# An audio tower on one core: a list of steps for each engine, and x read with six tokens to a partition

## What was changed

The one shared plan becomes five lists, one for each engine, so that two engines can have the same steps in different orders. The lists hold the same steps as before, and new ones, X0 to X3, on VectorE.

x is loaded so that partition p holds the tokens 6 p to 6 p + 5, 1536 bytes in one piece, into a new buffer `x_raw[g]` in which the batches lie one behind the other. X (the new function `lay`) copies it by VectorE into `x_in[g]` with the batches side by side, in two halves of three token slots, once all of the pair's loads have landed. Tile c now holds the tokens 6 p + c, so T0's copies out of PSUM write with a step of six elements to put the tokens back in order; each half of the copy touches all tokens, and so the first matmul of T1 waits for both.

SyncE's queue loads both batches of x's pair 1 directly behind pair 0's, ScalarE's queue no longer has a part of pair 1. Pairs 2 and 3 are loaded in one transfer of 125 partitions for each batch.

```diff
+        x_raw = [sb(f"x_raw{i}", [TOK, PAIR, NT, D]) for i in range(NG)]
...
-        plan = """
-            T0.0 S0.0 S0.8 T0.1 T0.2 T1.0 T0.3 T1.1 S0.5 T0.4 T1.2 T2.0 S0.1 T0.5 T1.3 S0.2 T0.6 T1.4 T0.7
-            T2.1 T3.0 S0.3 S0.4 T0.8 T1.5 A0.0 T2.2 T1.6 A0.1 T1.7 T2.3 T3.1 A0.2 S0.10 T1.8 T2.4 A0.3 S0.6
-            A0.4 T3.2 A0.5 T2.5 T2.6 T3.3 A0.6 T3.4 T2.7 A0.7 A0.8 S0.11 T2.8 A0.9 T3.5 A0.10 T3.6 A0.11
-            T3.7 A0.12 A0.13 A1.0 S0.12 S0.13 T3.8 A1.1 A1.2 A1.3 gate0.0 in0.0 gate0.1 A1.4 gate0.2 gate0.3
...
-            in0.11 A2.0 gate0.15 in0.12 A2.1 out0.11 in0.13 out0.12 gate1.0 gate1.1 A2.2 out0.13 in0.14 A2.3
-            gate1.2 in0.15 out0.14 gate1.3 A2.4 out0.15 A2.5 F0.0 F0.1 in1.0 in1.1 gate1.4 F0.2 out1.0
...
-            out1.10 gate1.15 A3.2 out1.11 in1.12 A3.3 gate2.0 in1.13 out1.12 gate2.1 A3.4 out1.13 A3.5
-            in1.14 in1.15 out1.14 gate2.2 gate2.3 in2.0 A3.6 out1.15 gate2.4 in2.1 F1.0 F1.1 gate2.5 A3.7
...
+        plan = {
+            "tensor": """
+                T0.0 T0.1 S0.8 T1.0 T0.2 S0.1 T0.3 S0.2 T0.4 T1.1 T2.0 S0.4 T0.5 T1.2 T2.1 T3.0 T2.2 T1.3 A0.0 A0.1
+                T3.1 A0.2 T1.4 A0.3 T3.2 A0.4 T1.5 A0.5 T2.3 T3.3 T2.4 T3.4 A0.8 A0.9 T2.5 A0.12 T3.5 A0.13 A1.0
+                A1.1 A1.2 in0.0 A1.3 in0.1 out0.0 in0.2 out0.1 A1.4 out0.2 A1.5 in0.3 in0.4 out0.3 in0.5 out0.4
...
+                A1.12 out0.11 in0.13 A1.13 out0.12 A2.0 out0.13 A2.1 in0.14 A2.2 in0.15 out0.14 A2.3 out0.15 in1.0
+                A2.4 F0.1 out1.0 A2.5 in1.1 in1.2 out1.1 in1.3 out1.2 in1.4 out1.3 in1.5 out1.4 in1.6 A2.8 out1.5
...
+                A3.0 out1.12 A3.1 in1.13 A3.2 in1.14 out1.13 A3.3 out1.14 in1.15 A3.4 out1.15 A3.5 in2.0 F1.1 in2.1
...
+            "scalar": """
+                S0.0 T0.1 T0.2 T0.3 T0.4 T1.1 T0.5 T1.2 T0.6 T2.1 T2.2 A0.0 T1.3 A0.1 T3.1 A0.2 A0.3 T1.4 T3.2 A0.4
+                T1.5 T2.3 A0.5 T3.3 T1.6 A0.8 T2.4 T3.4 A0.10 T2.5 A0.12 T3.5 T2.6 A1.0 A1.1 A1.2 in0.0 A1.3 in0.1
...
+                A1.12 in0.13 A2.0 A2.1 in0.14 A2.2 in0.15 A2.3 F0.0 in1.0 A2.4 F0.2 in1.1 in1.2 A2.5 in1.3 in1.4
+                in1.5 in1.6 A2.8 in1.7 in1.8 in1.9 A2.10 in1.10 in1.11 A2.12 in1.12 A3.0 A3.1 in1.13 A3.2 in1.14
+                A3.3 in1.15 A3.4 F1.0 in2.0 A3.5 in2.1 F1.2 in2.2 in2.3 in2.4 A3.8 in2.5 in2.6 in2.7 A3.10 in2.8
...
+            "vector": """
+                X0.0 T0.0 X1.0 S0.3 T1.0 S0.8 T0.2 S0.1 X2.0 S0.2 T0.4 X3.0 S0.5 S0.4 T2.0 T0.6 T0.7 S0.6 T1.2 T0.8
+                T3.0 T2.2 A0.2 T1.4 A0.3 T3.2 A0.5 T1.6 A0.6 T2.4 A0.7 T1.7 T3.4 A0.9 A0.10 T1.8 A0.11 T2.6 A0.13
+                T2.7 gate0.0 A1.2 gate0.1 gate0.2 T2.8 gate0.3 A1.3 gate0.4 T3.6 gate0.5 gate0.6 T3.7 A1.5 gate0.7
...
+            "gpsimd": """
+                T0.7 S0.10 S0.11 S0.12 S0.13 A0.6 T1.7 F0.0 T2.7 T3.7 A1.6 F0.3 F1.0 A2.6 A3.6 F1.3 F2.0 F2.3 F3.0
+                F3.3""",
+            "sync": """
+                A0.12 A1.12 F0.5 A2.12 F1.5 A3.12 F2.5 F3.5""",
+        }
...
-            src = x[PAIR * g + b].rearrange("(c p) d -> p c d", p=TOK)
-            for p in (slice(0, SPLIT), slice(SPLIT, TOK)):
-                eng.dma_start(x_in[g][p, :, b, :], src[p]).then_inc(x_in_ready[g], 16)
+        def load_x(eng, g, b, cuts=(0, SPLIT, TOK)):
+            src = x[PAIR * g + b].rearrange("(p c) d -> p c d", c=NT)
+            for p0, p1 in zip(cuts, cuts[1:]):
+                eng.dma_start(x_raw[g][p0:p1, b], src[p0:p1]).then_inc(x_in_ready[g], 32 // (len(cuts) - 1))
...
             load_x(sp, 0, 0)
+            for b in range(PAIR):
+                load_x(sp, 1, b)
...
-            load_x(sp, 1, 1)
...
             for g in (2, 3):
                 for b in range(PAIR):
-                    load_x(sp, g, b)
+                    load_x(sp, g, b, (0, TOK))
...
-            load_x(act, 1, 0)
...
+            def lay(g, _):
+                dve.wait_ge(x_in_ready[g], 32 * PAIR)
+                for h in range(2):
+                    cs = slice(NR * h, NR * (h + 1))
+                    nc.vector.tensor_copy(x_in[g][:, cs], x_raw[g][:, :, cs].rearrange("p b c d -> p c b d"))\
+                        .then_inc(x_laid.sem, 1)
...
-                        nc.vector.tensor_copy(buf_a[g][:, halves[h]], banks_of(g)[h][:, 0:HT]).then_inc(xt_ready.sem, 1)
+                        nc.vector.tensor_copy(buf_a[g][:, 0:T].rearrange("q (p c) -> q c p", c=NT)[:, NR * h:NR * (h + 1)],
+                                              banks_of(g)[h][:, 0:HT].rearrange("q (c p) -> q c p", p=TOK))\
+                            .then_inc(xt_ready.sem, 1)
...
-                    pe.wait_ge(x_in_ready[g], 32 * PAIR)
...
+                        if c % NR == 0:
+                            pe.wait_ge(x_laid.sem, x_laid.after(g, c // NR + 1))
...
-                        pe.wait_ge(ready.sem, ready.after(g, h + 1))
+                        pe.wait_ge(ready.sem, ready.after(g, 2 if s == 1 else h + 1))
```

More of the change, by code:

```diff
@@ L191, in audio_tower @@
         x_in_ready = [sem(f"x_in_ready{i}") for i in range(NG)]
+        x_laid = signal("x_laid", 2)
         x_turned = signal("x_turned", 2)
```

52 lines of the change are left out of this document (25 added, 27 removed).

## The program it belongs to

```
out = x
for i in 0, 1:  out = tanh(out @ W_in[i] + b_in[i])
out = |core| * out * out
for i in 1, 0:  out = tanh(out @ W_out[i] + b_out[i])
h = conv(out)                       # 15 taps over tokens, stride 2: 750 -> 375 tokens
x1 = layernorm(h)
h = h + relu(causal(x1 Wq' (x1 Wk')')) / row_count @ (x1 Wv') @ Wo'      # masked logits are 0
x2 = layernorm(h)
g = the two best of x2 @ gate_w + gate_b, softmax over these two          # 16 experts
y = x2 + sum over the two experts e of g[e] * (relu(x2 @ w1[e] + b1[e]) @ w2[e] + b2[e])
out = h + layernorm(y) * gamma + beta                                     # (8, 375, 64)
```

## Where the time went without the edit

| | |
|---|---|
| median of 3 runs | 227.31 us |
| the profiled execution | 228.51 us, its span 226.5 us |
| TensorE busy | 185.6 us (82%) |
| VectorE busy | 110.4 us (49%) |
| ScalarE busy | 94.7 us (42%) |
| GpSimd busy | 36.2 us (16%) |
| chain that ended last, by engine | PE 59%, DVE 12%, issue 12%, ACT 8% |
| costliest groups | L922 59.0 us, L931 54.5 us (TensorE), L448 54.6 us (ScalarE), L757 34.7 us (VectorE) |

### Its profile

How to read it: one execution, slowest core, us unless ns; L and a number is a source line. 1 busy time by engine, 2 the same in 40 slices (tenths; PEclk the granted TensorE clock), 3 DMA queues, 4 the chain that set the end, 5 groups by cost and what they waited for, 6 DMA issues and landing times.

```text
span 226.5 us, 2793 instructions
## 1 busy us (share of the span) xinstructions
PE 185.6 (82%) x932; PEld 88.1 (39%) x932; DVE 110.4 (49%) x279; ACT 94.7 (42%) x222; POOL 36.2 (16%) x50
## 2 busy tenths in 40 slices
...
GB/s 125 123 148 129 103 141 89 0 4 0 0 3 99 244 206 0 3 0 51 215 251 37 1 34 10 112 251 184 0 5 38 67 241 234 7 35 0 0 0 34
DMA packets 23584, 18.26 MB, mean 81 GB/s; under 512 B 14834, under 2 KB 19892, under 8 KB 23569
## 3 DMA queue, kind: packets, MB, share of 16 engines
...
q0 software_dynamic: 240, 0.38, 1.1%
q10 hardware_dynamic: 2117, 0.52, 1.0%
...
HBM read 17.12 MB, written 0.96 MB: 80 GB/s over the span
## 4 chain that ended last, share of the span: by engine, by line
PE 59%; DVE 12%; issue 12%; ACT 8%; DMA 3%; ACTq 2%; POOL 1%; POOLq 1%; DVEq 0%
PE z L922 18%; PE y L931 15%; PE z L825 4%; PE a L866 3%; PE z L808 3%; DMA x_in<-in_x_dram 3%; PE a L857 3%; ACT hid L448 2%; PE a L896 2%; PE z L814 2%; PE a L845 1%; PE a L887 1%; PE y L905 1%; PE a L872 1%; ACT buf_a L386 1%
## 5 line engine op out<-in xcount | busy, mean ns | idle before, releaser
L448 ACT ACTIVATE hid<-z 128x375 f32<-128x375 f32 x128 | 54.6, 481 | 49.2 <-PE z L922 49.0
L922 PE MATMUL z<-xg,w_s 64*128 64x375 f32 x256 | 59.0, 541 | 1.4 <-DVE xg L757 1.4
L931 PE MATMUL y<-hid,w_s 128*64 128x375 f32 x256 | 54.5, 504 | 3.2 <-ACT hid L448 3.2
L757 DVE TENSOR_TENSOR xg<-xa_t,gate_all 128x375 f32<-128x375 f32 x64 | 34.7, 559 | 33.5 <-PE z L922 29.8
L922 PEld LDWEIGHTS z<-xg,w_s 64*128 64x128 f32 x256 | 20.2, 191 | 32.9 <-ACT hid L448 24.0
L931 PEld LDWEIGHTS y<-hid,w_s 128*64 128x64 f32 x256 | 13.0, 136 | 33.4 <-ACT hid L448 26.8
L507 POOL TENSOR_TENSOR stat_A<-stat_A,minus_half 125x6 f32<-125x6 f32 x4 | 5.3, 1325 | 92.7 <-DVE stat_A L569 92.7
L507 POOL TENSOR_TENSOR stat_F<-stat_F,minus_half 125x6 f32<-125x6 f32 x4 | 6.0, 1506 | 50.4 <-DVE stat_F L569 50.4
L680 DVE SCALAR_TENSOR_TENSOR attn<-a,causal_cap 125x125 f32<-125x125 f32 (+1 forms) x16 | 5.5, 352 | 13.7 <-PE a L857 11.7
L507 POOL TENSOR_TENSOR stat_T<-stat_T,minus_half 125x6 f32<-125x6 f32 x4 | 5.6, 1394 | 30.3 <-DVE stat_T L569 30.3
L866 PE MATMUL a<-attn,xn 125*64 125x375 f32 (+2 forms) x48 | 8.0, 481 | 2.6 <-DVE attn L680 2.6
...
## 6 DMA issues: line engine op xcount, KB each, us to landing
...
w_s<-in_L_ffn_w_dram SPq DMA_DIRECT2D x1, 512.0 KB, 10.2
...
```

The lines of the kernel that those rows point to most:

```text
L448: act.activation(hid[:, n % HID, b], z[e % 2][b][:, 0:TO], ACT.Relu).then_inc(hid_ready.sem, 1)
L757: nc.vector.tensor_tensor(xg[:, n % XG], xa_t[g % 2][:], gate_all[:, e], ALU.mult).then_inc(xg_ready.sem, 1)
L922: mm(z[e % 2][b][:, 0:TO], w1_s[f, e, :], xg[f, n % XG], start=True, stop=True).then_inc(z_done.sem, 1)
L931: ins = mm(y[g % 2][b * D:(b + 1) * D, 0:TO], w2_s[:, e, :], hid[:, (E * g + e) % HID, b], start=e == 0, stop=e == E - 1)
```

## On the chip

The edit saved 5.7% of the run time.

The change takes the kernel from a median of 227.19 us to 213.66 us, a ratio of 0.943, interval [0.938, 0.947]: faster. The forecast was 209.6 us, range 200 to 220. The gain is 13.5 us by the medians; by the two profiled executions (228.51 and 213.57 us) it is 14.9, against 17.7 in the forecast.

A forecast was written before the change was run, and what follows sets the result against it. Bound: pair 0's chain from attention through gates to the first expert, then TensorE with gaps in the expert stage. Terms -11.2 + 0.7 - 7.2 = -17.7 us from 228.51 give 210.8, as median 209.6; range 200 to 220.

The forecast's parts named there:

- rival 2: Head: x's pair 3 or the gate weights land late and hold VectorE at X3.0 or S0.6; 215 us, 13%.
- the seams: Expert stage, where one pair's experts meet the next pair's: reordering removes TensorE waits of 4.9 and 3.3 us; counted -7.2 us.
- landed near 17: Head: x's pair 3, 9 us of loading issued from about 7 us, lands about when X3.0 comes up; nothing charged.
- +0.5: Head: S0.6's wait for the gate weights, bounds 0 and 15.8 us, taken small because four issues replace eight.
- The copies of x and T0: Start of pair 0's attention: two X copies at 0.4 us each, +0.8; T0's copies with a six-element step, +0.55.
- From A0.0 to the first expert: Pair 0's attention to first expert product: 12.2, 14.2 and 7.9 us plus 3 for lower clock, 37.3 instead of 48.2.
- cover of 2.7 us: GpSimd: S10 to S13 end by 42.1 us, before A0.6 is wanted at about 44.8; nothing charged.
- rival 3: Better than the sum: full clock through A0.12 (-3), no S0.6 wait, warm start of experts (-2); 202 us, 8%.
- Head only: Rival: the waits at the ends of pairs' experts are replaced by others in the new lists; 217 us, 17%.
- nothing: Rival: the stretch before the experts fills with new waits, its idle being a chain's; 224 to 230 us, 6%.
- slower: Rival: VectorE steps of the next pair's attention ahead of gate products stall the experts; 234 us with five stalls, 6%.
- rival 5: The rival also called slower: expert-stage stalls of 4.9 us each, some four possible places per seam; 234 us, 6%.

The follow-up runs named there:

- f0: The changed kernel itself, unedited, run again as base on the chip of the last group: 212.19 us, 0.918 of the kernel before.
- e1: The changed kernel with x's pairs 2 and 3 cut again at partition 112 into two loads per batch: 205.62 us, 0.891 of the kernel before.
- e4: The changed kernel with X3.0 moved behind T2.0 and S0.6 to just ahead of A0.5 on VectorE's list: 206.16 us, 0.892 of the kernel before.
- f1: The cut of e1 on the changed kernel again, on the same chip as f0: 209.45 us, 0.912 of the kernel before.
- f3: The changed kernel with e1's cut and S0.6 moved behind T3.2, on the chip of f0: 205.77 us, 0.894 of the kernel before.
- e8: The changed kernel with A2.4 and A2.5 again ahead of F0.0 and F0.1 where pair 0's experts end: 219.12 us, 0.953 of the kernel before.
- e7: The changed kernel with convolution T3.5 moved ahead of A0.12 on TensorE and ScalarE: 211.55 us, 0.912 of the kernel before.
- e9: The changed kernel with all edits of e1, e4 and e7 together: 205.69 us, 0.899 of the kernel before.

## Looking back

### Why the prediction was right, and where it failed

The number lies in the range and the verdict is the one forecast. The case it was made for (all steps as summed) did not hold in the head: rival 2, late loads, came about, at about its price of 5 us, and the seams gave back 2 of it. That the number came within some 4 us is in part luck: two misses went against each other. By the text's own test, "VectorE idle before X3.0 or S0.6 by a DMA for over 3 us", it was wrong there.

- **The step that failed:** x's pair 3 "landed near 17, about when X3.0 comes up. So no charge, but no room", and S0.6 "+0.5". Pair 3 came at 22.5 us with 3.58 us of wait, the gate weights at 33.0. The sum had 9 us for 768 KB by the rate of the output stores; from 7.80 us on it took 14.7, and 11.0 in f0. The rate taken, 85 GB/s, was not too high: the windows above show 115 to 126 at a share of 0.32 to 0.36. The sum had no term for a late start, and none for the loads issued behind them (expert weights at 13.19 us here, 10.83 in f0), which land beside them; how much each of the two takes is open. The price of a lower clock on the convolution (4.63 - 2.45 = 2.2 us) comes on top. A0.0: 29.9 forecast, 35.4 measured; with the loads off the path 28.6 to 29.8 (e1, e4, f1, f3). The rest of the sum for this step was sound to about 1 us. The argument "half as many issues" for S0.6 was the wrong quantity: the issues came down to 2.21 us from 6.31, and yet the gate weights were issued 3.9 us later here and only 0.5 earlier in f0. Nor do they land near their issue: it took 6.8 us here, 7.6 in f0, and 6.2 to 6.3 in e1 and f1, where S0.6 still waits 1.4 us.
- **The copies of x and T0.** X: 0.544 us each, 0.4 taken, bound 0.55. T0's copies with a step of six: 1.47 to 1.50 for two, 0.74 each, 0.55 taken, bound 1.1. Together 0.7 us under-counted.
- **From A0.0 to the first expert:** 36.85 us, forecast 37.3, and its parts hold too: 12.35, 13.9 and 10.6 us, where 12.2, 14.2 and 7.9 + 3 were forecast. T3.5 at half clock (4.47 us) is most of the +3 for the clock. Of the signs, the clock is 1.00 from 50 to 60 us (0.78 before) and 0.66 from 60 to 70 (0.67 before). In f1, 35.1 us.
- **GpSimd:** S10 to S13 ended at 46.7 (forecast 42.1, and S10 "after 45" was named as a sign against it). A0.6 then ran at 51.64, when its own input came, so the cover of 2.7 us had become 4.9 by the late head, and A0.6 lost nothing. The four ran late because their input landed at 41.4.

```profile
41.44 5.26 POOL L520 TENSOR_TENSOR w_s<-w_s,w_last 128x512 f32<-128x512 f32 x4 [7.39 <-DMA w_last<-in_L_ffn_w_dram]
...
43.93 3.18 DVE L661 TENSOR_TENSOR buf_b<-buf_a 128x375 f32<-128x375 f32 x2 [1.30 <-ACT buf_a L403]
...
51.64 1.33 POOL L524 TENSOR_TENSOR stat_A<-stat_A,minus_half 125x6 f32<-125x6 f32 x1 [4.94 <-DVE stat_A L586]
```

- **The seams:** 8.8 us with the rest of the stage, 6.5 forecast. The order of F0, A2.4 and A3.5 did what was said, and e8 shows that a seam costs more than its waits, by the clock behind them. "Last expert output near 198" came at 201.4, late by the head. The 2 us of rival 3's "warm start" came in part: 72.2 to 78 us at 0.81, 0.60 before.
- **The other rivals.** "Head only" failed on the seams, "nothing" and "slower" on both; of rival 5's stalls of 4.9 us each, two of 1.0 and 1.2 us are in the trace, where TensorE waits at A2.4 and A3.4. That the gates' trip is hidden held with the change (the broadcast was there at 68.8, with A1.1 and A1.2 still to do), and fails in e7 and e9; its "near 5 us after the gates" is 6.5 there.
